# First attention: the scores of two heads as plain fp32 products in two row tiles

### What is the reference?

```python
q = (Q @ W_q).reshape(B, Sq, NUM_HEADS, D_K).transpose(0, 2, 1, 3)
k = K @ W_k
v = K @ W_v
scores = jnp.einsum('bhqd,bkd->bhqk', q, k) / jnp.sqrt(jnp.float32(D_K))
scores = jnp.where(causal[None, None], scores, NEG_INF)
attn = jax.nn.softmax(scores, axis=-1)
out = jnp.einsum('bhqk,bkd->bhqd', attn, v)
...
x = x + jnp.tanh(g_xattn[0]) * _L0_xattn_ref(_layernorm(x, axis=-1), ctx_1024, ...)
```

### What was edited?

The scores of both heads become plain fp32 matmuls over K=64, the two heads in the upper and lower 64 rows of the array, each to its own bank, and block-causally cut to the columns that the mask keeps. k and q are stored once, in fp32; the low parts, with their DVE work, are gone. The ACT copy of q is one instruction on 128 partitions. `scores` handles both heads at once and stands in PE's step behind both transposes; it was split around the first of them before. One semaphore count releases both row maxima.

```diff
@@ -215,8 +215,8 @@
             "stats_done", "var_eps", "rstd_done", "xc_done", "xn_done"))
         xT_mm, xT_high, xT_low = counted("xT_mm"), counted("xT_high"), counted("xT_low")
         cT_mm, cT_high, cT_low = counted("cT_mm"), counted("cT_high"), counted("cT_low")
-        kv_mm, kv_high, kv_low, v_mm, v_done = (counted(n) for n in ("kv_mm", "kv_high", "kv_low", "v_mm", "v_done"))
-        q_mm, q_high, q_low = counted("q_mm"), counted("q_high"), counted("q_low")
+        kv_mm, kv_done, v_mm, v_done = (counted(n) for n in ("kv_mm", "kv_done", "v_mm", "v_done"))
+        q_mm, q_done = counted("q_mm"), counted("q_done")
         s_mm, max_done, exp_done, inv_done, norm_done = (counted(n) for n in (
             "s_mm", "max_done", "exp_done", "inv_done", "norm_done"))
         pT_mm, pT_even, pT_odd = counted("pT_mm"), counted("pT_even"), counted("pT_odd")
@@ -267,10 +267,10 @@
         rstd = sb("rstd", [P, TB], F32, p1)
         xTH, xTL = (sb(n, [P, 2, KD, SEQ], F32R, p1) for n in ("xTH", "xTL"))
         cTH, cTL = (sb(n, [P, KD, SEQ], F32R, p1) for n in ("cTH", "cTL"))
-        kH, kL = (sb(n, [P, 2, SEQ], F32R, p1) for n in ("kH", "kL"))
+        k_sb = sb("k_sb", [P, 2, SEQ], F32, p1)
         vT_sb = sb("vT_sb", [P, SEQ], F32, p1)
         v_sb = sb("v_sb", [P, 2, TB * DK], F32, p1)
-        q_st = sb("q_st", [P, 2, 2, SEQ], F32R, p1)
+        q_sb = sb("q_sb", [P, 2, SEQ], F32, p1)
         negmax = sb("negmax", [P, 8, TB], F32, p1)
         rowsum = sb("rowsum", [P, 8, TB], F32, p1)
         rowinv = sb("rowinv", [P, 8, TB], F32, p1)
@@ -425,9 +425,9 @@
                 def kv(b, par):
                     act.wait_ge(kv_mm, nth(b + 1))
                     for h in range(2):
-                        act.activation(kH[h * DK:(h + 1) * DK, par, :], prep_bank[0:DK, 0:SEQ], ACT.Copy)
+                        act.activation(k_sb[h * DK:(h + 1) * DK, par, :], prep_bank[0:DK, 0:SEQ], ACT.Copy)
                     act.wait_ge(v_mm, nth(b))
-                    act.activation(vT_sb[DK:P, :], prep_bank[DK:P, 0:SEQ], ACT.Copy).then_inc(kv_high, 1)
+                    act.activation(vT_sb[DK:P, :], prep_bank[DK:P, 0:SEQ], ACT.Copy).then_inc(kv_done, 1)
 
                 def v(b, par):
                     act.wait_ge(v_mm, nth(b + 1))
@@ -435,10 +435,8 @@
 
                 def q(b0, p):
                     act.wait_ge(q_mm, nth(b0 * PAIRS + p + 1))
-                    for h in range(2):
-                        rows = slice(h * DK, h * DK + DK)
-                        act.activation(q_st[rows, p % 2, h, :], q_bank[rows, 0:SEQ], ACT.Copy,
-                                       scale=DK ** -0.5).then_inc(q_high, 1)
+                    act.wait_ge(s_mm, nth(b0 * PAIRS + p - 1))
+                    act.activation(q_sb[:, p % 2, :], q_bank[:, 0:SEQ], ACT.Copy, scale=DK ** -0.5).then_inc(q_done, 1)
 
                 def exp(b0, p, h):
                     g = (b0 * PAIRS + p) * 2 + h
@@ -519,32 +517,16 @@
                     low(cT_high, b + 1, cTL[:, :, :], prep_bank[:, :].rearrange("p (k n) -> p k n", k=KD),
                         cTH[:, :, :], cT_low)
 
-                def kv(b, par):
-                    dve.wait_ge(kv_high, nth(b + 1))
-                    for h in range(2):
-                        rows = slice(h * DK, h * DK + DK)
-                        i = dve.tensor_tensor(kL[rows, par, :], prep_bank[0:DK, 0:SEQ], kH[0:DK, par, :].bitcast(F32), ALU.subtract)
-                    i.then_inc(kv_low, 1)
-
-                def q(b0, p):
-
-                    for h in range(2):
-                        rows, other = slice(h * DK, h * DK + DK), slice((1 - h) * DK, (1 - h) * DK + DK)
-                        dve.wait_ge(q_high, nth((b0 * PAIRS + p) * 2 + h + 1))
-                        dve.scalar_tensor_tensor(out=q_st[other, p % 2, h, :], in0=q_bank[rows, 0:SEQ], scalar=DK ** -0.5,
-                                                 in1=q_st[rows, p % 2, h, :].bitcast(F32), op0=ALU.mult,
-                                                 op1=ALU.subtract).then_inc(q_low, 1)
-
                 def rowmax(b0, p, h):
                     r = (2 * p + h) % 8
                     u = b0 * PAIRS + p
-                    dve.wait_ge(s_mm, nth(u * 2 + h + 1))
+                    dve.wait_ge(s_mm, nth(u + 1))
                     dve.wait_ge(pT_mm, nth((u - 4) * 2 + h + 1))
                     dve.sem_inc(dve_goes, 1)
 
                     dve.tensor_tensor_reduce(probs[:, r, 0:P], s_bank[h][:, 0:P], mask[:, P:2 * P], -1.0, -MASKED * 10,
                                              ALU.add, ALU.min, negmax[:, r, 0:1])
-                    dve.tensor_tensor_reduce(probs[:, r, P:BLK], s_bank[h][:, SEQ:2 * SEQ], mask[:, :], -1.0, -MASKED * 10,
+                    dve.tensor_tensor_reduce(probs[:, r, P:BLK], s_bank[h][:, P:BLK], mask[:, :], -1.0, -MASKED * 10,
                                              ALU.add, ALU.min, negmax[:, r, 1:2]).then_inc(max_done, 1)
 
                 def inverse(b0, p):
@@ -577,8 +559,6 @@
                         cT(nb)
                     if ok and r % PAIRS == 2:
                         xT(nb, npar)
-                    if ok and r % PAIRS == 3:
-                        kv(nb, npar)
                     if there(b0, r + 4):
                         rowmax(b0, r + 4, 0)
                         rowmax(b0, r + 4, 1)
@@ -594,8 +574,6 @@
                         residual(b - 1)
                     if there(b0, r + 3):
                         inverse(b0, r + 3)
-                    if there(b0, r + 5):
-                        q(b0, r + 5)
                     if there(b0, r + 2):
                         pT(b0, r + 2)
                     if some and r % PAIRS == 4:
@@ -606,7 +584,6 @@
                 cT(0)
                 xT(0, 0)
                 low_part(dve, WQ)
-                kv(0, 0)
                 dve.wait_ge(gates_done, 1)
                 dve.wait_ge(const_done, CONSTS)
                 loop(dve, step)
@@ -644,7 +621,7 @@
 
                 def v(b):
 
-                    pe.wait_ge(kv_low, nth(b + 1))
+                    pe.wait_ge(kv_done, nth(b + 1))
                     for t in range(TB):
 
                         i = pe.matmul(prep_bank[:, SEQ + t * DK:SEQ + (t + 1) * DK], vT_sb[DK:P, t * P:(t + 1) * P],
@@ -656,7 +633,7 @@
                     b, par, j = batch_of(b0, p)
                     if j == 0:
                         pe.wait_ge(xT_low, nth(b + 1))
-                    pe.wait_ge(q_low, nth(2 * u))
+                    pe.wait_ge(q_done, nth(u))
                     cols = slice(j * P, (j + 1) * P)
                     n = 0
                     for k in range(KD):
@@ -665,18 +642,19 @@
                             n += 1
                     i.then_inc(q_mm, 1)
 
-                def scores(b0, p, h):
+                def scores(b0, p):
                     u = b0 * PAIRS + p
                     b, par, j = batch_of(b0, p)
-                    if j == 0 and h == 0:
-                        pe.wait_ge(kv_low, nth(b + 1))
-                    pe.wait_ge(q_low, nth(2 * u + h + 1))
-                    pe.wait_ge(max_done, nth(2 * u + h - 1))
+                    if j == 0:
+                        pe.wait_ge(kv_done, nth(b + 1))
+                    pe.wait_ge(q_done, nth(u + 1))
+                    pe.wait_ge(max_done, nth(2 * u))
+
                     for t in range(TB):
-                        ps = s_bank[h][:, t * SEQ:(t + 1) * SEQ]
-                        qt = q_st[:, p % 2, h, t * P:(t + 1) * P]
-                        pe.matmul(ps, qt, kH[:, par, :], start=True, stop=False)
-                        i = pe.matmul(ps, qt, kL[:, par, :], start=False, stop=True)
+                        for h in range(2):
+                            rows = slice(h * DK, h * DK + DK)
+                            i = pe.matmul(s_bank[h][:, t * P:t * P + (t + 1) * P], q_sb[rows, p % 2, t * P:(t + 1) * P],
+                                          k_sb[rows, par, 0:(t + 1) * P], start=True, stop=True)
                     i.then_inc(s_mm, 1)
 
                 def pT(b0, p, h):
@@ -719,16 +697,14 @@
 
                 def step(b0, r):
                     nb, npar, ok = ahead(b0, r, 1)
-                    if there(b0, r + 4):
-                        scores(b0, r + 4, 0)
                     if there(b0, r + 2):
                         pT(b0, r + 2, 0)
-                    if there(b0, r + 4):
-                        scores(b0, r + 4, 1)
                     if there(b0, r + 5):
                         q(b0, r + 5)
                     if there(b0, r + 2):
                         pT(b0, r + 2, 1)
+                    if there(b0, r + 4):
+                        scores(b0, r + 4)
                     if there(b0, r + 1):
                         values(b0, r + 1)
                     if there(b0, r):
```

### Where does the old version spend its time?

How to read it: one execution, slowest core, us unless ns; L and a number is a source line. 1 busy time by engine, 2 the same in 40 slices (tenths; PEclk the granted TensorE clock), 3 DMA queues, 4 the chain that set the end, 5 groups by cost and what they waited for, 6 DMA issues and landing times. The chain is left out here.

```text
span 1027.5 us, 25098 instructions
## 1 busy us (share of the span) xinstructions
PE 930.1 (91%) x7074; PEld 762.7 (74%) x7074; DVE 768.7 (75%) x2574; ACT 748.8 (73%) x2136; POOL 524.5 (51%) x992
## 2 busy tenths in 40 slices
PE   4999999999999999999999699997999966677775
PEld 3888888888888888888888555546999965344443
DVE  3788888888888888888888645536666684989984
ACT  4788878888888888888888565554555524799996
POOL 3544444445444544444443422364444492788885
PEclk9999999999999999999999889998999988999999
DMA  8100000000000000012000000001111000000001
GB/s 215 38 2 22 21 20 0 20 20 20 0 20 20 20 0 20 20 54 89 0 1 2 22 1 0 1 1 31 32 31 31 21 1 1 11 31 20 31 31 42
DMA packets 26539, 24.78 MB, mean 24 GB/s; under 512 B 5248, under 2 KB 25856, under 8 KB 26496
## 3 DMA queue, kind: packets, MB, share of 16 engines
q1 hardware_dynamic: 26208, 24.26, 8.0%
q10 hardware_dynamic: 288, 0.00, 0.0%
HBM read 20.06 MB, written 4.19 MB: 24 GB/s over the span
## 5 line engine op out<-in xcount | busy, mean ns | idle before, releaser
L375 POOL TENSOR_SCALAR probs<-probs,rowinv 128x128 f32<-128x128 f32 x256 | 96.0, 375 | 290.0 <-DVE rowinv L553 290.0
L678 PE MATMUL bank<-kH,q_st 128*128 128x256 f32 x512 | 148.9, 312 | 3.5 <-DVE q_st L534 2.4
L440 ACT ACTIVATE q_st<-bank 64x256 fp32r<-64x256 f32 x256 | 96.5, 377 | 56.9 <-PE bank L664 53.4
L679 PE MATMUL bank<-kL,q_st 128*128 128x256 f32 x512 | 133.8, 283 | 0.0
L449 ACT ACTIVATE probs<-probs,negmax 128x256 f32<-128x256 f32 x256 | 127.8, 499 | 0.0
L688 PE MATMUL bank<-ident,probs 128*128 128x128 f32 x768 | 126.0, 273 | 1.0 <-DVE probsT L557 0.7
L534 DVE SCALAR_TENSOR_TENSOR q_st<-bank,q_st 64x256 fp32r<-64x256 f32 x256 | 108.1, 422 | 25.1 <-ACT q_st L440 15.6
L376 POOL TENSOR_SCALAR probs<-probs,rowinv 128x256 f32<-128x256 f32 x256 | 123.4, 482 | 0.0
L701 PE MATMUL bank<-probsT,v_sb 128*64 128x256 f32 (+1 forms) x1024 | 111.5, 338 | 1.5 <-DVE oL L512 1.5
L547 DVE CUSTOM_DVE_ANT_0 probs<-bank,mask 128x256 f32<-128x256 f32 x256 | 107.5, 420 | 0.0
L678 PEld LDWEIGHTS bank<-kH,q_st 128*128 128x128 f32 x512 | 97.8, 191 | 5.8 <-DVE q_st L534 3.4
(11 more groups left out here) (234 smaller groups left out, 2768.9 us busy)
## 6 DMA issues: line engine op xcount, KB each, us to landing
x_all<-in_x_dram SPq DMA_DIRECT2D x16, 256.0 KB, 2.8
ctx_sb<-in_ctx_dram SPq DMA_DIRECT2D x16, 256.0 KB, 3.0
ctx<-in_ctx_dram SPq DMA_DIRECT2D x16, 256.0 KB, 2.7
out_dram<-x_all SPq DMA_DIRECT2D x16, 256.0 KB, 2.2
raw<-in_L_xattn_W_q_dram SPq DMA_DIRECT2D x1, 1024.0 KB, 8.2
raw<-in_L_xattn_W_o_dram SPq DMA_DIRECT2D x1, 1024.0 KB, 11.3
raw<-in_L_ffn_w_gate_dram SPq DMA_DIRECT2D x1, 1024.0 KB, 7.5
raw<-in_L_ffn_w_up_dram SPq DMA_DIRECT2D x1, 1024.0 KB, 10.2
```

The costliest lines, as they stand in the source:

```text
L440: act.activation(q_st[rows, p % 2, h, :], q_bank[rows, 0:SEQ], ACT.Copy, scale=DK ** -0.5).then_inc(q_high, 1)
L678: pe.matmul(ps, qt, kH[:, par, :], start=True, stop=False)
L679: i = pe.matmul(ps, qt, kL[:, par, :], start=False, stop=True)
```

### How long did it take before?

| | before |
|---|---|
| median of 3 executions | 1030.05 us (1029.66 to 1030.25) |
| span of the profiled execution | 1027.5 us |
| mean granted TensorE clock | 0.979 |
| busy share PE / DVE / ACT / POOL | 91% / 75% / 73% / 51% |
| 100 to 500 us: PE busy | 400.0 of 400 us, granted clock 1.00 |
| 300 to 400 us: DVE / ACT / POOL busy | 83.4 / 82.3 / 46.4 us of 100 |
| 60 to 540 us: matmuls of L679, four to a pair step | 445 |

### Faster or slower?

Change in run time: +10.7%.

| | before | after |
|---|---|---|
| median time | 1029.86 us (1029.61 to 1030.25) | 1140.19 us (1138.78 to 1141.11) |
| ratio, 95% interval | | 1.1073 [1.1056, 1.1089] |
| span of the profiled execution | 1027.5 us | 1137.0 us |
| busy PE / DVE / ACT / POOL | 91 / 75 / 73 / 51% | 83 / 54 / 62 / 46% |
| pair step in the first attention, mean | 4.31 us | 5.17 us |

The kernel became 110 us slower. The mean steps come from the starts of the first and the last of the 128 scores, which are 127 steps apart: from 20.4 to 567.4 us before, and from 20.2 to 676.4 us after. 127 steps of 0.86 us more give 109 of the 110 us.

The account below looks back on a forecast made before the run. PE bounds the first attention before; after, a loop of 5.03 us was to set each step instead of 4.31. 128 steps of 0.72 us more give 92 us, plus a few for the residual update: about 1126 us, range 1090 to 1170.

Parts of the forecast that it names:

- The loop: Each first-attention step runs from scores through row maxima, reciprocal, first head's normalisation, transposes and q to the next scores: 5.03 us.
- scores 0.85 for 0.80: First loop term, on PE: four fp32 matmuls need 0.80 us, as the fp32 values product of two heads does.
- the last steps to DVE and to PE: Loop terms: last score to row maximum on DVE, 0.38 us; normalised first head to PE, about 0.15, an estimate.
- first transposes and q: Loop terms on PE after the first head's normalisation: first transposes about 0.25 us, q 0.72 us.
- the 1 us forecast: PE has about 1.8 us of values and projection for 2.8 us between scores and transposes, so idles about 1 us.
- a batch's extra work would hide in this idle time: Most per-batch extras were to fit into PE's idle time of about 1 us per step.
- the reciprocal is held behind the row maxima: On DVE, the reciprocal for pair r+3's normalisation stands behind both row maxima of pair r+4, which wait for all its scores.
- the residual update: On the same DVE path as the loop, it was to add a few us to the whole time.
- PE's own work would shrink by little: On PE, four fp32 matmuls needing 0.80 us replace eight high/low ones, so its work changes little.
- The other outcome: Reciprocal not held, PE stays the bound, a step loses 0.2 us of scores work: about 1005 us; faster at all, 0.06.
- The fear that they would not overlap: If the two row tiles of the scores do not overlap, scores cost some 0.5 us more: about 1185 us.

### Why was the prediction right?

The prediction was 1126 us, in a range from 1090 to 1170; the time was 1140.19. The main cause is PE's order: with the scores of both heads moved behind the transposes, each step closes a loop through scores, both row maxima, reciprocal, first head's normalisation, transposes, q and transposes. One plain turn takes 5.05 us after, where PE's own work alone set a mean step of 4.31 before; the mean step rose to 5.17. With the scores alone moved back to the head of PE's step, the changed kernel took 1028.62 us, 0.1% under the kernel before; with the old scores kept and only the order changed, the kernel took 1150.3 us. (There the longest path round went through the low part of q and DVE's copy of the transposed probabilities, and not through the normalisation.)

- **The loop.** It was read from durations of the kernel before as 5.03 us and measured 5.05. Single terms were off and cancelled: scores 0.85 for 0.80, taken from the values product; the last steps to DVE and to PE 0.31 and 0.07 for 0.38 and 0.15; first transposes and q 0.06 and 0.07 dearer. PE's idle time before the transposes is 0.91 us in a plain step for the 1 us forecast, although the 1.8 us of values and projection that it was taken from are 1.62 us from start to start. That a batch's extra work would hide in this idle time held: most steps that carry some take 5.04 to 5.06 us like the plain ones, and only two in every second batch take 5.20.
- **Each link.** That the reciprocal is held behind the row maxima was shown by moving it ahead of them: the plain step fell to 4.46 us and the kernel to 1088.94 us, with DVE's copy as the next link. With the copy moved ahead too it took 1035.88 us.
- **The size.** The forecast was 14 us low. The term that was mis-sized most is the residual update, put at "a few us" on the same DVE path. It takes 0.75 us on DVE behind the row maxima once per batch, and the step with it takes 5.78 to 5.86 us, 0.73 to 0.81 more than a plain one; 16 of them add 12 us, some 8 more than the forecast has. The path was not quite the one named: it leads from the update straight to the output projection, for which PE waits 1.3 to 1.4 us, while the path over the reciprocal would have held the next transposes almost as long. The steps of 5.20 us add about 2.4 us, and 0.02 us more in each plain turn 2.6.
- **What was thought to shrink.** That PE's own work would shrink by little was right. In the order of the change, but with DVE's reciprocal and copy taken out of the loop, a plain step is 3.93 us where it was 4.03; with the scores moved back to the head of the step it is 4.08. The other outcome, that the reciprocal is not held and a step loses 0.2 us (1005 us), did not come: the reciprocal was held, and where it was not, PE's work was less by half of that and the residual update took more than it back, 1035.88 us. Taking DVE's busy share from about 83% of a stretch to about 58%, with the scores first, brought nothing there, since PE was the bound.
- **The row tiles.** The fear that they would not overlap, worth 1185 us (the sum with its 0.5 us a step gives 1190), did not come true: 0.85 us for the four matmuls, where 768 columns one after the other would need an estimated 1.29 us, by the 0.43 us that a plain fp32 matmul of 256 columns over the whole array takes later in the same program. Records of 256 columns begin in pairs, a pair every 0.22 us. The Trainium skill, page "TensorE: Matmul & The Clock Gate", section "Part 3: Packing small matmuls — row/col tiling", says that matmuls in different row tiles run at the same time; the trace agrees. The same section says that matmuls start strictly in program order. There the traces differ: in a kernel with the heads one after the other, four 128-column records began before the first 256-column record, which belongs to the second matmul of the program, and with the heads alternating, records of the scores began at 121.60 us ahead of three records, to 121.97, of an earlier line in the other tile. The measurement decides, as far as recorded starts can be trusted. That every engine runs its queue in the order written therefore does not hold, in these records, on PE across the two row tiles.

The 0.1% gained with the scores moved back is not a gain in the steps: a plain one is 4.08 us for 4.03, and the first q begins 1.2 us sooner. What stays open is what one release for both row maxima costs by itself; it was not tried alone.

### What carries over to other kernels?

In a software pipeline over several in-order engines, follow each wait round: an operation placed one slot later on one engine can close a loop through operations that only share a queue with what it feeds. The step is then the sum of the loop's durations and not the busiest engine's work, and busy shares fall everywhere. Cheaper operations on engines with slack gave nothing here; where a product is rewritten, keep its place in the queue and change the place in a run of its own. Several paths can lie side by side in such a loop, and every one has to be cut: moving the scores on PE gave back 112 us and moving two small operations on DVE 104, but moving only the reciprocal gave back 51, since the other path held PE next.

### What did the runs show of the hardware that was not expected?

Plain fp32 matmuls with K=64 in two row tiles, 768 moving columns in all, took 0.85 to 0.86 us whether the heads alternated in the program or came one after the other. Two records of 256 columns, one for each tile, began every 0.22 us, the time of one record over the whole array. By the recorded starts, a matmul for a free row tile began ahead of earlier ones of the program for the busy tile. On PE's side the four matmuls equal about the products of high and low parts that they replace, eight matmuls at about 0.12 us each. Where they stand counts as much: a plain step was 3.93 us with them next to the values product and 4.08 us with them between the projection and the transposes, against 4.03 us before. The granted clock stayed 1.00 from 100 to 500 us even where PE was busy for only 85% of the time.
